# Macaron block on one core: routing by blocks of four tiles, units without rows first, and gates whose bias TensorE adds

## The chip, the cores and the metric

The kernel runs on one core of one Trainium2 chip. The metric is device microseconds of one execution. The engines are TensorE (PE in the rows; PEld is its weight load), VectorE (DVE), ScalarE (ACT), GpSimd (POOL) and SyncE (SP). Each has its own instruction stream; they meet at semaphores, and an instruction that waits holds up everything behind it on its engine.

## The reference

The input is 16 batches of 256 rows of 128 numbers, in fp32. Three stages follow one another, each adding to x:

```
x = x + 0.5 * ffn(layernorm(x))
x = x + retention(layernorm(x))
x = x + 0.5 * ffn(layernorm(x))

ffn(x):   shared = gelu(x @ w1.T + b1) @ w2.T + b2            # 512 inner columns
          top 2 of 8 experts by softmax(x @ router_w.T + router_b), weights made to sum to 1
          routed = sum over the 2 experts of weight * (same form with the expert's w1, b1, w2, b2)
          return shared + routed

retention(x), per batch, 16 heads, key width 8, value width 16:
          q, k = rotary(x @ Wq + bq), rotary(scaled(x @ Wk + bk));  v = x @ Wv + bv;  g = x @ Wg + bg
          qk = (q k^T) * mask;  qk = qk / max(|sum qk|, 1);  out = qk @ v
          out = (out - mean) / sqrt(var + 1e-5)     # per head
          return (silu(g) * out) @ Wo + bo
```

The biases are not zero. All is fp32; where TensorE multiplies wide operands, the kernel splits them into a high and a low part and makes three passes.

## The kernel before, in words

The 4096 rows are 32 tiles of 128. Four tiles are a block (8 blocks), eight tiles a quarter (4 quarters). A **layer** (one FFN) runs through units of 512 rows: 8 shared units, then 23 routed ones. The routed rows are gathered by expert: the routing chooses the experts of each tile, gives each row a place, and GpSimd scatters the normalised rows to these places in HBM (`scattered`); of the 23 units, 20 hold rows in the first layer and 19 in the second, the rest only padding. SyncE loads a unit's rows from there (`load_rows`, L421) in the order of a table that the unit tables (`unit_tables`, L319) make from the counts. Before the first load SyncE waits for all scatters and for all padding fills (L442, L443).

**Retention** works on one batch of 256 rows per round, `step(b)`, in 18 rounds, in a pipeline over three batches: in one round the projections of batch b, the scores and outputs of b-1, and the gating and output projection of b-2. The order in each engine's stream is written out by hand in `step` of the functions `tensor`, `scalar`, `vector` and `gpsimd`.

The places that the change touches in a round:

- TensorE's `values_and_gates(c)` (L982), for c = 0 and 1 (halves of 128 rows): three passes of 512 columns into `v_bank` (values in the first 256 columns, gates in the others), through `three_passes` (L61). It waits for `g_kept`, which VectorE counts when both halves of the bank are read.
- VectorE's `keep_values` (L1242) adds the values' bias (L1247) and the gates' bias (L1251, `r_g_raw`), 128x256 each.
- ScalarE's silu (L1186, `r_g_act<-r_g_raw`, 128x512) stands late in the round, behind the cast of the next x (L1114). It waits until VectorE has read the old contents of `g_act[p]`, that is, for `gated` of batch b-2.
- VectorE's `gated` (L1341), `normed * g_act[p]` of batch b-2, stands behind `masks(1, 2, b)` (L1229): the mask of the score pair that TensorE makes immediately ahead of `values_and_gates(1)`.

There are two buffers of `g_act`, p = b % 2, so batch b writes the buffer that `gated` of batch b-2 reads in the same round:

```
            if old:
                dve.wait_ge(s["normed_done"], b - 1)
                dve.wait_ge(s["g_done"], b - 1)
                ...
                dve.tensor_tensor(gated..., normed..., g_act[p]..., ALU.mult).then_inc(s["gated_done"], 1)
```

The **routing of layer 1** is laid into the retention rounds, by quarters: `HIDDEN = ((0, 6), (1, 10), (2, 14))` gives the quarter and its first round. In that round VectorE makes the statistics of eight tiles (`stats`); in the next ScalarE normalises rows (`act_rows`, L192, 4 tiles each, two blocks) and TensorE turns and routes the first block (`turn`, L202, `route`, L214; L206 in the rows is the turn); then the second block and the second copies; in round first+3 VectorE chooses (`choose_first`, `choose_second`), and ScalarE makes the tanh of the gate weights (L266) at its end, ahead of `keep_out(1)` (L1129); in round first+4 come places (`place`, L277, `place_rows`, L290), and GpSimd's scatters follow, four a round. The last quarter's statistics come after retention (L71 in the rows at the end), the rest of its routing in the first steps of layer 1. Odd rounds 1 to 11 also hold VectorE's `take_rows` (L1201): it adds the first layer's results to x for two further batches, and makes their statistics.

Of the kernel before, what the change touches and what calls it, by code (L numbers as in the profile page):

```python
# [94 lines left out]
def row_buffers(sb, sem, name):  # L95
# [10 lines left out]
    gates_done=QUARTERS, places_done=QUARTERS, scattered=16 * TOP * TILES, experts_done=1)  # L106
# [28 lines left out]
def routing_buffers(sb, sem, s):  # L135
# [11 lines left out]
        row_of=sb("row_of", [P, ROUTED_UNITS], I32), router_w=sb("router_w", [P, EXPERTS]),  # L147
# [13 lines left out]

class Routing:
# [6 lines left out]
    def stats(self, dve, chain, k):  # L169
        row_stats(dve, chain, self.t["x"], self.r["m"], quarter_tiles(k))  # L170

    def scale(self, pool, k):
        row_scale(pool, self.t, self.r["m"], quarter_tiles(k), self.f * QUARTERS + k + 1)
# [8 lines left out]
    def first_rows(self, dve, b):  # L182

        m = self.r["m"]
        dve.wait_ge(m["rstd_done"], self.f * QUARTERS + b // 2 + 1)
# [6 lines left out]
    def act_rows(self, act, b, copy, done):  # L192

        m = self.r["m"]
        act.wait_ge(m["shift_done"], self.f * QUARTERS + b // 2 + 1)
# [123 lines left out]
    def unit_tables(self, dve, chain):  # L319
# [37 lines left out]
        dve.tensor_copy(r["fill_row"][:, :], next_row[:, :]).then_inc(self.s["experts_done"], 1)  # L357
# [29 lines left out]
class Layer:  # L387


    def __init__(self, t, f):  # L390
        self.t, self.f, self.s, self.c, self.r = t, f, t["s"], t["c"], t["r"]
        self.routing = Routing(t, f)
        self.scattered, self.y_rows = t["scattered"][f], t["y_rows"][f]
        self.late = ((2, 0), (3, 3)) if f == 0 else ((3, 1),)
        self.tables_at = 5 if f == 0 else 3
# [4 lines left out]
    def sync(self, sp):  # L400
# [20 lines left out]
        def load_rows(u, p):  # L421
# [7 lines left out]
        need(sp, "experts_done", 1)  # L429
# [12 lines left out]
        need(sp, "scattered", 16 * TOP * TILES)  # L442
# [195 lines left out]
    def vector(self, dve, chain, between=None):  # L638
# [28 lines left out]
        def step(u, like):  # L667
            p = like % 2
            for quarter, first in self.late:
                if like == first:  # L670
                    routing.first_rows(dve, 2 * quarter)
                    routing.first_rows(dve, 2 * quarter + 1)
# [55 lines left out]
HIDDEN = ((0, 6), (1, 10), (2, 14))  # L728


def block_tiles(j):
    return slice(j * UT, (j + 1) * UT)
# [7 lines left out]
def retention_tables(sb, sem):  # L740
# [6 lines left out]
    for name in ("qk_hi", "qk_lo", "vg_hi", "vg_lo"):  # L747
        w[name] = sb(f"r_{name}", wide, F32R)
    w["m"] = row_buffers(sb, sem, "batch")
# [3 lines left out]
def retention(t, w, work_space, psum, sem, routing):  # L753
# [5 lines left out]
    value_mean, m = w["value_mean"], w["m"]  # L759
    sb = work_space  # L760
# [22 lines left out]
    g_raw = [sb(f"g_raw{p}", [P, CH, 2 * D]) for p in range(2)]  # L783
# [18 lines left out]
        "v_done", "v_kept", "g_kept", "g_done", "scored", "masked", "k_turned", "k_dec_done", "state_done",  # L802
# [20 lines left out]
    def prepare(dve, chain):  # L823
# [11 lines left out]
        chain.then(dve.tensor_copy(vg_hi[:, :], vg_raw[:, :]))  # L835
        dve.wait_ge(s["tables"], 16 * len(tables))
# [14 lines left out]
    def gpsimd(pool):  # L851
# [16 lines left out]
        def scatters(like, late):  # L868

            for quarter, first in HIDDEN[:-1]:  # L870
                at = like - first - 4
                if not 0 <= at < 4:
                    continue
                if at == 0:
                    rows = range(4) if late else ()
                else:
                    rows = range(4 * at + 2 * late, 4 * at + 2 * late + 2)
                for n in rows:
                    routing.scatter(pool, quarter, n // QT, n % QT)

        def step(b, like):
# [29 lines left out]
            scatters(like, 1)  # L911
            if 1 <= like <= BATCH:
# [3 lines left out]
            for quarter, first in HIDDEN:  # L916
                if like == first:
                    routing.scale(pool, quarter)
                    routing.ids(pool, quarter)
# [4 lines left out]
    def tensor(pe):  # L924
# [38 lines left out]
        def turn_heads(c, b):  # L963
# [3 lines left out]
            if c == 0:  # L967
                for quarter, first in HIDDEN:
                    if b in (first + 1, first + 2):
# [707 lines left out]
```

## Time and profile before

| what | value |
|---|---|
| median of 3 runs | 915.08 us (914.65 to 918.32) |
| profiled execution | 921.1 us, its span 919.3 us |
| mean granted TensorE clock | 0.869 |
| PE busy | 750.2 us, 82% of the span |
| DVE busy | 710.6 us, 77% |
| POOL busy | 525.1 us, 57% |
| ACT busy | 510.5 us, 56% |
| chain of waits, by engine | PE 52%, POOL 14%, DVE 13%, issue 12%, DMA 4%, ACT 3% |

In the trace the first layer reaches to about 290 us, retention from there to 660, the second layer from 666 to about 900; the rest adds and stores. A granted clock of 1.00 is 2.4 GHz, 0.50 is 1.2 GHz; a stretch between these held both. An idle time in brackets at the end of a row is that of the engine ahead of the instruction, with what released it.

### The profile page before, as it was taken

The numbers are of one execution on the slowest core, as the hardware profiler recorded it, in microseconds if no ns is written. First come the engines' busy times: TensorE is split into PE (matmuls) and PEld (weight loads), VectorE is DVE, ScalarE is ACT, GpSimd is POOL, SyncE is SP. The second block draws the span as 40 slices with busy tenths as digits, with TensorE's granted clock in tenths as the row PEclk, the third lists the DMA queues.
The fourth block names the chain that finished last, engine by engine and source line by source line (L and its number), as shares of the span: only waits on it lengthen the run. The fifth ranks groups of instructions, "written<-read, shape, count | busy, mean of one in ns | idle before, by whom it ended". The sixth has DMA issues, their size and how long they took to land.

```text
span 919.3 us, 16699 instructions
## 1 busy us (share of the span) xinstructions
PE 750.2 (82%) x4344; PEld 570.9 (62%) x4344; DVE 710.6 (77%) x1881; ACT 510.5 (56%) x1102; POOL 525.1 (57%) x541
## 2 busy tenths in 40 slices
PE   3688479999990898988997899879498799999940
PEld 3577358888870556655665566556376688888830
DVE  5888759999982588896776688665588799999934
ACT  2555258988970444453552446333364488989840
POOL 1777705666675254765544777576584316767670
PEclk9998879999995589997795799687589899999975
DMA  8011635565634000000000000000012545655519
GB/s 299 32 53 50 188 86 158 163 169 156 166 89 147 18 24 23 3 1 1 1 2 0 16 13 16 7 18 19 15 43 77 157 112 156 168 160 166 154 46 280
DMA packets 67850, 79.40 MB, mean 86 GB/s; under 512 B 8881, under 2 KB 49969, under 8 KB 67377
## 3 DMA queue, kind: packets, MB, share of 16 engines
q1 hardware_dynamic: 57808, 58.11, 22.5%
q0 software_dynamic: 9984, 20.60, 6.6%
q8 instruction: 27, 0.44, 0.2%
q14 instruction: 31, 0.25, 0.1%
HBM read 56.00 MB, written 28.00 MB: 91 GB/s over the span
## 4 chain that ended last, share of the span: by engine, by line
PE 52%; POOL 14%; DVE 13%; issue 12%; DMA 4%; ACT 3%; SPq 1%; POOLq 0%; DVEq 0%; ACTq 0%
PE m_bank L63 9%; PE m_bank L65 9%; PE m_bank L64 9%; POOL scattered L316 7%; PE r_score L944 5%; PE r_out L958 4%; POOL r_o_rstd L866 3%; POOL y_rows L474 2%; PE m_bank L527 2%; PE m_bank L536 2%; DVE r_probs L1229 2%; DVE m_h_lo L688 1%; DMA y_rows<-m_y,number 1%; DMA last_y<-y_rows 1%; PE r_turn L1064 1%
## 5 line engine op out<-in xcount | busy, mean ns | idle before, releaser
L474 POOL DMA_INDIRECT y_rows<-m_y,number x184 | 191.3, 1040 | 62.6 <-issue 62.0
L688 DVE TENSOR_TENSOR m_h_lo<-m_h,m_h_hi 128x512 fp32r<-128x512 f32 x248 | 171.6, 692 | 3.4
L606 ACT ACTIVATE m_h<-m_bank,bias_of 128x512 f32<-128x512 f32 x184 | 128.6, 699 | 42.6 <-PE m_bank L65 39.6
L678 DVE CAST m_h_hi<-m_h 128x512 fp32r<-128x512 f32 x248 | 111.7, 451 | 26.0 <-ACT m_h L606 25.4
L1229 DVE TENSOR_TENSOR r_probs<-r_score,r_mask 128x512 f32<-128x512 f32 x128 | 87.7, 687 | 47.5 <-PE r_score L944 46.3
L866 POOL TENSOR_TENSOR r_o_rstd<-r_o_var,r_power 128x16 f32<-128x16 f32 x32 | 93.1, 2910 | 47.6 <-DVE r_o_var L1268 47.4
L316 POOL DMA_INDIRECT scattered<-late_rows,place x64 | 68.0, 1063 | 32.5 <-issue 18.8
L63 PE MATMUL m_bank<-m_x_hi,m_w_hi 128*128 128x512 f32 x184 | 80.9, 440 | 2.8 <-DVE m_x_lo L647 2.8
L958 PE MATMUL r_out<-r_probs,r_values 128*32 128x128 f32 x1024 | 81.3, 317 | 0.0
L316 POOL DMA_INDIRECT scattered<-rows,place x64 | 65.6, 1025 | 24.7 <-issue 16.2
L65 PE MATMUL m_bank<-m_x_hi,m_w_lo 128*128 128x512 f32 x184 | 73.2, 398 | 0.0
L65 PE MATMUL m_bank<-m_h_hi,m_w_lo 128*128 128x512 f32 x184 | 73.1, 397 | 0.0
L606 ACT ACTIVATE m_h<-m_bank,sh_raw 128x512 f32<-128x512 f32 x64 | 44.0, 687 | 52.4 <-PE m_bank L65 52.2
L64 PE MATMUL m_bank<-m_x_lo,m_w_hi 128*128 128x512 f32 x184 | 73.0, 397 | 0.0
L63 PE MATMUL m_bank<-m_h_hi,m_w_hi 128*128 128x512 f32 x184 | 72.6, 395 | 0.0
L64 PE MATMUL m_bank<-m_h_lo,m_w_hi 128*128 128x512 f32 x184 | 71.6, 389 | 0.0
L958 PEld LDWEIGHTS r_out<-r_probs,r_values 128*32 128x32 f32 x1024 | 46.7, 123 | 27.9 <-issue 17.9
L662 DVE TENSOR_TENSOR m_w_lo<-m_w_raw,m_w_hi 128x512 fp32r<-128x512 f32 x92 | 62.8, 683 | 0.0
L580 ACT CAST m_w_hi<-m_w_raw 128x512 fp32r<-128x512 f32 x92 | 58.2, 633 | 0.0
L472 POOL TENSOR_TENSOR turn_row<-turn_row 1x1 f32 (+1 forms) x46 | 9.0, 196 | 85.9 <-DVE number L701 85.7
L623 ACT ACTIVATE m_y<-m_bank,tail_of 128x128 f32<-128x128 f32 x184 | 52.1, 372 | 10.1 <-issue 5.4
L944 PE MATMUL r_score<-r_spread_hi,r_keys_hi 32*128 32x512 f32 x128 | 37.6, 585 | 9.8 <-DVE r_probs L1229 8.1
(225 smaller groups left out, 1879.2 us busy)
## 6 DMA issues: line engine op xcount, KB each, us to landing
m_unit_rows<-scattered SPq DMA_DIRECT2D x46, 260.0 KB
m_w_raw<-in_experts SPq DMA_DIRECT2D x46, 258.5 KB
m_w_raw<-in_experts SPq DMA_DIRECT2D x46, 256.0 KB, 2.7
scattered<-in_padding SPq DMA_DIRECT2D x16, 260.0 KB
y_in<-y_rows SPq DMA_DIRECT2D x16, 256.0 KB, 3.9
last_y<-y_rows SPq DMA_DIRECT2D x8, 512.0 KB, 7.4
y_rows<-m_y,number POOLq DMA_INDIRECT x184
x<-in_x SPq DMA_DIRECT2D x4, 512.0 KB, 5.6
```

The lines of the kernel that those rows point to most:

```text
L63: pe.matmul(out, w_hi, x_hi, start=start, stop=False)
L64: pe.matmul(out, w_hi, x_lo, start=False, stop=False)
L65: return pe.matmul(out, w_lo, x_hi, start=False, stop=stop)
L316: pool.indirect_dma_start(self.scattered, bass.IndirectOffsetOnAxis(ap=self.r["place"][c][:, tile:tile + 1], axis=0), self.rows[k][c][:, j ...
L474: pool.indirect_dma_start(y_rows, bass.IndirectOffsetOnAxis(ap=number[p][:, j:j + 1], axis=0), c["y"][p][:, j, :], None).then_inc(s[f"y_se ...
L606: act.activation(c["h"][:, k, :], up_bank[k][:, :], ACT.Gelu_apprx_tanh, bias=bias).then_inc(s["gelu_done"], 1)
L678: dve.tensor_copy(c["h_hi"][:, p, k, :], c["h"][:, k, :]).then_inc(s["h_high"], 1)
L688: dve.tensor_tensor(c["h_lo"][:, p, k, :], c["h"][:, k, :], c["h_hi"][:, p, k, :].bitcast(F32), ALU.subtract).then_inc(s["h_split"], 1)
L866: pool.tensor_tensor(o_rstd[:, cols], o_var[:, cols], power[:, cols], ALU.pow).then_inc(s["rstd_done"], 1)
L944: last = pe.matmul(score_bank[h % 2][:, :, :], keys_part[q][rows, cols], spread_part[q][rows, :, cols], start=k == 0, stop=k == 2)
L958: last = pe.matmul(out_bank[c][quad:quad + 32, half, :], values[q][:, c, h // 2, h % 2, :], probs[:, c, h, :], start=c == 0 and h % 2 == 0 ...
L1229: dve.tensor_tensor(probs[:, c, 4 * g:4 * g + 4, :], score_bank[g % 2][:, :, :], mask[:, 4 * g:4 * g + 4, :], ALU.mult).then_inc(s["masked ...
```

## The change

Four edits:

1. **Gates.** TensorE adds the gates' bias: a fourth matmul of 256 columns, with K = 2 (a row of the bias' high part and one of its rest, against ones), behind the three passes. VectorE's addition L1251 and the buffers `g_raw` are gone. The silu is made from PSUM in two halves of 128x256: `gate_act(0)` stands right ahead of the cast of the keys, `gate_act(1)` where the silu was. `g_kept`, which TensorE waits for before it writes the bank again, is now counted by the silu, and TensorE also waits for `v_kept`.
2. **Routing by blocks.** Block j (0 to 6) has its statistics in round 4+2j, ScalarE's first copy in 5+2j and second in 6+2j, both in front of the round, and the turn and route in 6+2j (j up to 5). Quarters are chosen in rounds 8, 12 and 16; tanh and places follow in 9, 13 and 17, the tanh now in front of ScalarE's round. Scatters begin in round 9. After retention only the last block's statistics are left; the unit tables of layer 1 come one unit step earlier (step 2).
3. **Unit order.** The table of unit numbers is reversed, so that the units without rows come first.
4. **What loads wait for.** A unit without rows waits for the unit tables alone, a unit with rows also for GpSimd's signal behind the last scatter (`wait_of`, `units_ready`); SyncE's wait for all scatters is gone, that for all fills stays.

```
-const[:, C_UNIT:...] = np.arange(ROUTED_UNITS)
+const[:, C_UNIT:...] = np.arange(ROUTED_UNITS)[::-1]
...
+            ready = sp.value_load(r["wait_of"][0:1, bass.ds(u, 1)], min_val=1, max_val=4)
+            sp.wait_ge(s["units_ready"], ready)
             sp.dma_start(c["unit_rows"][p][:, :, :], scattered[bass.ds(first, UNIT), :]
...
-        need(sp, "scattered", 16 * TOP * TILES)
         need(sp, "filled", 16 * EXPERTS)
...
     def send_units(self, pool):
+        self.need(pool, "scattered", 16 * TOP * TILES)
+        self.need(pool, "units_ready", 1)
+        pool.memset(t["ready"][:, :], 0.0).then_inc(s["units_ready"], 1)
...
-        self.late = ((2, 0), (3, 3)) if f == 0 else ((3, 1),)
-        self.tables_at = 5 if f == 0 else 3
+        self.late = ((2, 0), (3, 3)) if f == 0 else ((3, 0),)
+        self.tables_at = 5 if f == 0 else 2
...
-HIDDEN = ((0, 6), (1, 10), (2, 14))
+def event(like, first):
+    b = (like - first) // 2
+    return b if (like - first) % 2 == 0 and 0 <= b < BLOCKS - 1 else None
+def stats_block(like):
+    return event(like, 4)
+def rows_block(like):
+    return event(like, 5)
+def turn_block(like):
+    b = event(like, 6)
+    return b if b is not None and b < BLOCKS - 2 else None
+def choose_quarter(like):
+    return like // 4 - 2 if like in (8, 12, 16) else None
+def place_quarter(like):
+    return like // 4 - 2 if like in (9, 13, 17) else None
...
                 wait_past(pe, s["g_kept"], CH * b + c)
+                wait_past(pe, s["v_kept"], CH * b + c)
...
+                for k, (x_part, w_part) in enumerate(((x_hi, vg_hi), (x_lo, vg_hi), (x_hi, vg_lo))):
+                    pe.matmul(v_bank..., x_part[:, cols], w_part[:, :], start=k == 0, stop=False, ...)
+                pe.matmul(v_bank[:, 1, :], pair_ones[:, :], g_bias[:, :], start=False, stop=True,
+                          skip_group_check=True).then_inc(s["v_done"], 1)
...
+        def gate_act(c, b, p):
+            act.wait_ge(s["v_kept"], CH * b + c + 1)
+            if c == 0:
+                wait_past(act, s["gated_done"], b - 1)
+            act.activation(g_act[p][:, c, :], v_bank[:, 1, :], ACT.Silu).then_inc(s["g_kept"], 1)
...
             if like < BATCH:
+                gate_act(0, b, p)
                 act.wait_ge(s["keys_done"], b + 1)
                 act.copy(keys_hi[p][:, :], keys[p][:, :]).then_inc(s["keys_high"], 1)
...
-                act.wait_ge(s["g_kept"], CH * (b + 1))
-                wait_past(act, s["gated_done"], b - 1)
-                act.activation(g_act[p][:, :, :], g_raw[p][:, :, :], ACT.Silu).then_inc(s["g_done"], 1)
+                gate_act(1, b, p)
...
-            dve.tensor_tensor(g_raw[p][:, c, :], v_bank[:, 1, :], vg_bias[:, 2 * D:], ALU.add
-                              ).then_inc(s["g_kept"], 1)
...
-            route[1].stats(dve, chain, 3)
+            route[1].stats(dve, chain, block_tiles(BLOCKS - 1))
```

ScalarE, one round with a turned block to keep (`x_t_all`), from the cast of q to the silu; before:

```order
L1158 CAST r_q_hi<-r_q_all 128x256
L1122 ACTIVATE r_spread_hi<-r_q_all,const 128x256 x4
L212 COPY x_t_all<-r_heads 128x512
L1165 CAST r_keys_hi<-r_keys 128x256
L1129 COPY r_out_turned<-r_out 128x256
L1122 ACTIVATE r_spread_lo<-r_q_lo,const 128x256 x4
L1136 COPY r_heads<-r_heads 128x256
L1176 COPY r_y_turned<-r_turn 128x512
L1144 ACTIVATE r_squares<-r_heads 128x256
L1107 ACTIVATE r_xn<-x,batch_shift,batch_rstd 128x128 x2
L1114 CAST r_x_hi<-r_turn 128x256
L1186 ACTIVATE r_g_act<-r_g_raw 128x512
```

and now:

```order
L1214 CAST r_q_hi<-r_q_all 128x256
L1168 ACTIVATE r_spread_hi<-r_q_all,const 128x256 x4
L220 COPY x_t_all<-r_heads 128x512
L1176 ACTIVATE r_g_act<-r_v 128x256
L1221 CAST r_keys_hi<-r_keys 128x256
L1182 COPY r_out_turned<-r_out 128x256
L1168 ACTIVATE r_spread_lo<-r_q_lo,const 128x256 x4
L1189 COPY r_heads<-r_heads 128x256
L1232 COPY r_y_turned<-r_turn 128x512
L1197 ACTIVATE r_squares<-r_heads 128x256
L1153 ACTIVATE r_xn<-x,batch_shift,batch_rstd 128x128 x2
L1160 CAST r_x_hi<-r_turn 128x256
```

The first half of the silu now stands ahead of the cast of the keys, the copies for the turned heads and the low part of the spread queries; the second half follows the last row, where the whole silu was.

TensorE, middle of a round, the score pair of heads 8 to 11 of the second half (`r_score`), then the second half of values and gates (`r_v`); before:

```order
L958 MATMUL r_out<-r_probs,r_values 32x128 x4
L944 MATMUL r_score<-r_spread_hi,r_keys_hi 128x512 x2
L944 MATMUL r_score<-r_spread_lo,r_keys_hi 128x512 x2
L944 MATMUL r_score<-r_spread_hi,r_keys_lo 128x512 x2
L63 MATMUL r_v<-r_vg_hi,r_x_hi 128x512
L64 MATMUL r_v<-r_vg_lo,r_x_hi 128x512
L65 MATMUL r_v<-r_vg_hi,r_x_lo 128x512
L974 MATMUL r_heads<-ident,r_out_turned 128x128 x2
L954 MATMUL r_out<-r_q_dec,r_state 128x128
```

and now:

```order
L1002 MATMUL r_out<-r_probs,r_values 32x128 x4
L988 MATMUL r_score<-r_spread_hi,r_keys_hi 128x512 x2
L988 MATMUL r_score<-r_spread_lo,r_keys_hi 128x512 x2
L988 MATMUL r_score<-r_spread_hi,r_keys_lo 128x512 x2
L1032 MATMUL r_v<-r_vg_hi,r_x_hi 128x512
L1032 MATMUL r_v<-r_vg_hi,r_x_lo 128x512
L1032 MATMUL r_v<-r_vg_lo,r_x_hi 128x512
L1034 MATMUL r_v<-r_g_bias,r_pair_ones 128x256
L1017 MATMUL r_heads<-ident,r_out_turned 128x128 x2
L998 MATMUL r_out<-r_q_dec,r_state 128x128
```

The place of the projection is the same, directly behind the scores; the bias matmul is added. (L63 to L65 were the lines of a helper.)

VectorE, end of retention, from `gated` of the last batch to the statistics; before:

```order
L258 TENSOR_TENSOR both<-chosen 128x64
L260 TENSOR_TENSOR apart<-top 128x8
L1376 TENSOR_TENSOR x<-r_v,r_x_plus 128x256
L272 TENSOR_SCALAR late_rows_0<-turned_apart 128x8
L274 TENSOR_SCALAR late_rows_1<-turned_apart 128x8
L295 TENSOR_TENSOR before<-r_heads,next_row 128x64
L297 TENSOR_TENSOR next_row<-next_row,r_heads 128x8
L299 TENSOR_TENSOR score<-before,chosen 128x64
L300 TENSOR_REDUCE place<-score 128x8
L299 TENSOR_TENSOR score<-before,chosen 128x64
L300 TENSOR_REDUCE place<-score 128x8
L71 BN_STATS m_stats<-x 128x6 x8
```

and now:

```order
L1367 TENSOR_TENSOR r_normed<-r_heads,r_factor 128x512
L1384 TENSOR_TENSOR r_gated<-r_normed,r_g_act 128x512
L1417 TENSOR_TENSOR x<-r_v,r_x_plus 128x256
L71 BN_STATS m_stats<-x 128x6 x4
L75 TENSOR_TENSOR m_diff<-m_stats 128x4
L76 TENSOR_TENSOR m_minus_mean<-m_stats 128x4
L77 TENSOR_TENSOR m_var<-m_stats 128x4
L78 TENSOR_TENSOR m_diff<-m_diff 128x4
L80 SCALAR_TENSOR_TENSOR m_var<-m_var,m_diff 128x4
L81 TENSOR_SCALAR m_minus_mean<-m_minus_mean 128x4
L82 TENSOR_SCALAR m_var<-m_var 128x4
L660 TENSOR_TENSOR m_x_lo<-x_t_all,m_x_hi 128x512
```

The rest of choosing and placing stands ahead of the last round's work, and four tiles instead of eight have their statistics behind the last x.

## Rows read from the trace of the kernel before

**Rows 1.** Stretches: span, busy us and instructions of each engine, PEclk, DMA share, GB/s

```profile
389.44:407.49 18.05, 15.64 (x139) 10.42 (x143) 16.88 (x49) 8.39 (x22) 10.34 (x11) 1.00 0.00 1
...
426.28:452.41 26.13, 25.13 (x157) 17.67 (x157) 16.12 (x47) 10.36 (x28) 11.83 (x11) 0.68 0.00 1
...
579.65:599.80 20.15, 20.10 (x93) 13.22 (x95) 12.35 (x36) 5.55 (x14) 7.37 (x7) 0.50 0.01 1
...
407.49:649.00 241.51, 212.03 (x1521) 144.17 (x1521) 169.76 (x492) 104.01 (x262) 144.20 (x130) 0.79 0.03 9
```

**Rows 2.** Timeline, PE, round 5: start us, us, line, out<-in, [idle before <-releaser]

```profile
390.72 0.50 PE L944 MATMUL r_score<-r_spread_hi,r_keys_hi 32*128 32x512 f32 x2 [0.71 <-DVE r_probs L1229]
...
393.97 0.39 PE L944 MATMUL r_score<-r_spread_hi,r_keys_lo 32*128 32x512 f32 x2
...
394.29 0.50 PE L63 MATMUL r_v<-r_vg_hi,r_x_hi 128*128 128x512 f32 x1
...
394.86 0.39 PE L65 MATMUL r_v<-r_vg_hi,r_x_lo 128*128 128x512 f32 x1
...
399.27 1.16 PE L1092 MATMUL r_v<-r_o_raw,r_y_turned 128*128 128x128 f32 x8
...
401.92 0.30 PE L996 MATMUL r_turn<-ident,r_keys 128*128 128x128 f32 x1 [1.49 <-issue]
```

**Rows 3.** Timeline, DVE and ACT, the same round

```profile
389.65 0.42 DVE L1251 TENSOR_TENSOR r_g_raw<-r_v,r_vg_bias 128x256 f32<-128x256 f32 x1
...
389.98 0.68 DVE L1229 TENSOR_TENSOR r_probs<-r_score,r_mask 128x512 f32<-128x512 f32 x1
...
394.40 0.69 DVE L1229 TENSOR_TENSOR r_probs<-r_score,r_mask 128x512 f32<-128x512 f32 x1
...
395.26 0.63 DVE L1341 TENSOR_TENSOR r_gated<-r_normed,r_g_act 128x512 f32<-128x512 f32 x1
...
397.37 0.42 ACT L1144 ACTIVATE r_squares<-r_heads 128x256 f32<-128x256 f32 x1
...
399.08 0.63 ACT L1186 ACTIVATE r_g_act<-r_g_raw 128x512 f32<-128x512 f32 x1
```

**Rows 4.** Waits of PE, 407.49:649.00: waited for: us, times, longest

```profile
PE r_heads L206 <- ACT rows L198: 7.1, 2, 4.2
...
PE r_heads L974 <- ACT r_out_turned L1129: 6.3, 6, 2.3
...
PE r_heads L206 <- ACT late_rows L198: 4.7, 1, 4.7
```

**Rows 5.** Timeline, ACT and PE, around the tanh of one quarter

```profile
579.13 0.21 ACT L266 ACTIVATE turned_apart<-apart 128x8 f32<-128x8 f32 x1 [1.83 <-DVE apart L260]
...
579.65 0.69 PE L974 MATMUL r_heads<-ident,r_out_turned 128*128 128x128 f32 x2 [2.29 <-ACT r_out_turned L1129]
```

**Rows 6.** Timeline, ACT, round 0

```profile
309.04 1.28 ACT L1186 ACT_TABLE_LOAD   x1
```

**Rows 7.** Timeline, DVE and PE, end of retention

```profile
660.01 0.42 DVE L1376 TENSOR_TENSOR x<-r_v,r_x_plus 128x256 f32<-128x256 f32 x1 [0.91 <-PE r_v L1092]
...
663.09 1.64 DVE L71 BATCH_NORM_STATS2 m_stats<-x 128x6 f32<-128x128 f32 x8
...
665.69 0.68 DVE L647 TENSOR_TENSOR m_x_lo<-x_t_all,m_x_hi 128x512 fp32r<-128x512 f32 x1
...
666.43 0.79 PE L63 MATMUL m_bank<-m_x_hi,sh_hi 128*128 128x512 f32 x1 [4.74 <-DVE m_x_lo L647]
```

**Rows 8.** Timeline, PE, layer 1, shared to routed units

```profile
728.64 0.66 PE L527 MATMUL m_bank<-ident,m_unit_rows 128*128 128x128 f32 x4 [3.48 <-DMA m_unit_rows<-scattered]
...
730.70 0.80 PE L63 MATMUL m_bank<-m_x_hi,m_w_hi 128*128 128x512 f32 x1 [1.40 <-DVE m_x_lo L647]
```

**Rows 9.** Timeline, PE, layer 0, same junction

```profile
119.53 1.12 PE L527 MATMUL m_bank<-ident,m_unit_rows 128*128 128x128 f32 x4 [15.22 <-DMA m_unit_rows<-scattered]
```

**Rows 10.** DMA queues, 114:115: packets, MB, share of 16 engines

```profile
q1 hardware_dynamic: 12, 0.02, 5.7%
```

More of the change, by code:

```diff
@@ L868, in scatters @@
         def scatters(like, late):
[L870 to L879, printed above, removed]
+            quarter, at = (like - 9) // 4, (like - 9) % 4
+            if like < 9 or quarter > 1:
+                rows = ()
+            elif at == 0:
+                rows = range(4) if late else ()
+            else:
+                rows = range(4 * at + 2 * late, 4 * at + 2 * late + 2)
+            for n in rows:
+                routing.scatter(pool, quarter, n // QT, n % QT)
         def step(b, like):
@@ L1037, in step @@
                 outputs(0, 8, b, q)
-                for quarter, first in HIDDEN:
-                    if b in (first + 1, first + 2):
-                        routing.route(pe, 2 * quarter + b - first - 1, route_bank)
+                if turn_block(b) is not None:
+                    routing.route(pe, turn_block(b), route_bank)
                 pe.wait_ge(s["k_dec_done"], b)
@@ L1058, in step @@
                 outputs(1, 0, b, q)
+            if not mid and place_quarter(like) is not None:
+                pe.wait_ge(s["heads_kept"], (b - 1) * CH)
+                routing.place(pe, place_quarter(like), route_bank)
             if old:
@@ L1150, in step @@
                 square(1, b - 1, p)
-            for quarter, first in HIDDEN:
-                if like == first + 1:
-                    routing.act_rows(act, 2 * quarter, 0, t["s"]["rows_first"])
+            if place_quarter(like) is not None:
+                routing.tanh(act, place_quarter(like))
+            if rows_block(like) is not None:
+                routing.act_rows(act, rows_block(like), 0, t["s"]["rows_first"])
+            if rows_block(like - 1) is not None:
+                routing.act_rows(act, rows_block(like - 1), 1, t["s"]["rows_second"])
             if like < BATCH:
@@ L1359, in step @@
                 take_rows(block_in(like))
[L1360 to L1364 removed]
+            if stats_block(like) is not None:
+                routing.stats(dve, chain, block_tiles(stats_block(like)))
+            if choose_quarter(like) is not None:
+                routing.choose_first(dve, chain, choose_quarter(like))
             if like + 1 < BATCH:
@@ L1369, in step @@
                 variance(0, 2 * b - 1, q, b)
-            for quarter, first in HIDDEN:
-                if like == first + 3:
-                    routing.choose_second(dve, chain, quarter)
+            if choose_quarter(like) is not None:
+                routing.choose_second(dve, chain, choose_quarter(like))
             if old:
```

127 lines of the change are left out of this document (61 added, 66 removed).

## The prediction

> **What bounds the kernel now.** I read the page first (time, busy shares, chain of waits), then PE's waits and clock over the retention rounds, then one undisturbed round on three engines, then the junctions of the stages. The chain of waits runs over PE for half of the span, so PE's in-order stream is the first suspect. The stretches [rows 1] say how it stands in retention: in a clean round of 18.05 us PE works 15.64 us at full clock, DVE 16.88, ACT 8.39 and POOL 10.34. PE's few idle times are short: 0.71 us for a mask and 1.49 us before the next round [rows 2]. So a round is a tight loop of PE and DVE in which ACT has room, but only as long as nobody waits for ACT. Over 407.49 to 649.00 the granted clock is 0.79 on average; as the clock has two levels, 1.00 and 0.50, that is 2 x 0.21 x 241.51 = 101.4 us at half rate. What PE loses in that stretch is waits and clock.
>
> PE's waits there [rows 4] name the routing: 7.1 and 4.7 us in which the turn waits for ACT's rows, and 6.3 us for the copy of the turned heads, which stands behind the tanh that waits for DVE [rows 5]. At the end of retention PE waits 4.74 us [rows 7], in layer 1 before the first routed unit 3.48 and 1.40 us [rows 8], in layer 0 at the same place 15.22 us [rows 9].
>
> **A. The gates, in the rounds.** The diff's two waits close a loop that was open before. PE's second projection waits for `g_kept`, which the first half of the silu now counts; that silu waits for `gated` of the same round, because it writes the buffer which `gated` reads; `gated` stands on DVE behind the mask of the score pair that PE makes immediately ahead of the projection. So PE must finish the scores, then wait for mask, reciprocal, `gated` and half a silu, one after another. In the clean round [rows 2, 3]: the scores end at 393.97 + 0.39 = 394.36, the mask starts at 394.40, `gated` runs from 395.26 to 395.89. The silu of 128x256 I take at 0.42 us, as ScalarE's operation of that shape at 397.37. It ends at 396.31; with a handover of some 0.05 us on each side (the mask's start lies 0.04 behind the scores) PE goes on at 396.4 instead of 394.29: a wait of 2.1 us, estimated, between 1.8 (if the pipelined ends come sooner) and 2.6 (if ACT is behind). It comes in each round with a `gated` and a new batch, 2 to 15: 14 rounds.
>
> Beside it, per round: the removed addition L1251 gives 0.33 us where PE waits for a mask (390.72), for the next mask starts 389.98 - 389.65 later than it would; the second addition lies beside PE's work. The two bias matmuls of 256 columns: two of 512 columns step by 394.86 - 394.29 = 0.57, 0.28 each, so half of that, 0.14, for each, together 0.28; from below 0, if a pass of two rows were free, which no row shows. The Trainium skill ("TensorE: Matmul & The Clock Gate", "Why this matters for your kernels") says that a single matmul over 32 of the 128 rows takes as long as a full one; by that the upper end holds, and the trace of before, which has no so small K, can't show it. The output projection writes the bank whose gates the second half of the silu reads: 399.08 + 0.42 = 399.50 against its start at 399.27, some 0.3 with the handover [rows 2, 3]. Together 2.1 - 0.33 + 0.28 + 0.3 = 2.35 us in a round.
>
> In the five rounds with `take_rows` among the 14 (3, 5, 7, 9, 11) PE has a cover: it waits 1.49 us anyway, for DVE, which is the longer engine there [rows 1, 2]. DVE's delay is what counts: its second `values` wait for PE until about 397.5, some 1.2 us later than they began, less 0.33 for the addition that went: 0.9 us. So A = 9 x 2.35 + 5 x 0.9 = +25.7 us. What stands behind the waiting silu on ACT (keys, turned heads, low queries) is wanted by PE only behind the second projection or in the next round, so I cost it at nothing; if it is late, the 2.6 covers it.
>
> **B. Routing in the rounds.** The rows' copies now stand one round ahead of the turn, and the tanh at the front of a round whose choice was made in the round before. The 7.1 + 4.7 us go, and of the 6.3 us I take 4, the two waits behind a tanh (the longest 2.29 [rows 5]); the others are short and stay. B = -15.8 us. POOL's scatters and scales, moved between rounds, lie in its free time: it works 144.20 of 241.51 us [rows 1].
>
> **C. The clock.** The stretch 426.28 to 452.41 (clock 0.68) and the clean round hold nearly the same work: 25.13 - 15.64 = 9.49 us more of PE, some 2.5 of it for the 18 more matmuls. That makes 7.0 us for 2 x 0.32 x 26.13 = 16.7 us at half rate: 0.42 us lost for one at half rate. The half rate begins at waits: the one of 2.29 us is followed by 20.15 us at 0.50 [rows 1, 5], that of 1.49 by none in its round [rows 1, 2]. The old triggers go with B, and 14 waits of 2.1 us come, which is between those two. If each brought 17 us, that would be 237 us; if none did, 0. I take the middle, 118 against 101.4: C = 17 x 0.42 = +7.1. Its ends are the rivals 1 and 2.
>
> **D. Start and junctions.** In round 0 the table load of 1.28 us [rows 6] comes with the first half of the silu and so ahead of the cast of the keys, with the pipeline still empty: +1.3 (0 if the keys aren't waited for). At the end of retention the last x is there at 660.43; the statistics to the split take 665.69 - 663.09 = 2.60, of four tiles instead of eight 0.82 less, and 0.74 lead from there to PE: 660.43 + 1.78 + 0.74 = 662.95 against 666.43 [rows 7]: -3.5 (0 if the choice, which moves into rounds 16 and 17, delays x as much). In layer 1 the tables, fills and first loads come a unit step earlier, the first units need no scatter: of 3.48 + 1.40 I take -3.5 [rows 8]; ends 0 and -4.9. In layer 0 the padding fills still move just before the wait ends (q1 at 114 to 115 [rows 10]), and SyncE still waits for them, so units without rows can't start before: 0, with -1 as the far end, of the 15.22 [rows 9].
>
> **Sum.** 25.7 - 15.8 + 7.1 + 1.3 - 3.5 - 3.5 = +11.3 on the profiled execution's 921.1 (span 919.3 and 1.8 around it): 932.4. That execution lies 6.0 above the median of 915.08; so 926.4, say 926. With a third of C's way to either end (39 us at half rate, 17 us), A's bounds (-4 to +7) and the ends of D, which can't all fall on one side, the forecast's own range is 908 to 944.
>
> **Rivals.**
> 1. The clock holds, and the change is faster. The waits of 2.1 us don't bring PE down, as 1.49 did not. With a quarter of the falls (59 us at half rate) C is -42 x 0.42 = -17.8 instead of +7.1: 926 - 25 = 901; with none -42.6, 876. It decides from about 91 us at half rate downwards, where the sum is zero (11.3 / 0.42 = 27 us below my 118). For it: every release in B removes a wait that was longer. Against: 2.29 is near 2.1, and it brought 20 us.
> 2. Every wait brings a fall. Three quarters (177 us) give 76 x 0.42 = +32, thus 951; all of them 976. For it: the loop comes once in a round, so that PE never runs a round through. Against: the 1.49.
> 3. The routing's waits move and don't go. Rounds 8, 12 and 16 now hold statistics, choice and a turn at once on DVE, which already bounds rounds; then B is near 0: 942.
> 4. The gate loop does not close as I read it, because `gated` runs earlier than the order says. I give it no chance of its own: the order on DVE is fixed and both waits stand in the code; it would be about 900 and lies in rival 1's stretch.
>
> **How the numbers follow.** Forecast 0.5, rival 1 0.25, rival 2 0.15, rival 3 0.1. Less than 0.5% (910.5 to 919.7) can't be told from no change here. Faster: 0.24 of rival 1, 0.07 from the forecast's lower end, 0.02 of rival 3: 0.33. Same: 0.10 of the forecast, 0.01 and 0.02: 0.13. Slower: 0.33, 0.15 and 0.06: 0.54. The range leaves the far halves of rivals 1 and 2 out: 892 to 955.
>
> **What would show it.** A, right: in rounds 2 to 15 PE waits about 2 us ahead of the second `r_v`, released by ACT's `r_g_act`, and this waits for DVE's `r_gated`; wrong: no such wait, or one under 1.5. B: no wait at the turn for ACT's rows, none of 2 us behind a tanh. C: the granted clock of the retention stretch, near 0.78; over 0.85 means rival 1, under 0.68 rival 2. D: the first matmul of layer 1 2.5 us behind the last x, no wait before its first routed unit, and still about 15 us in layer 0. If PE's wait is there but the rounds without `take_rows` are no longer than 17 us, then something else had been the bound, and my sum is wrong.

## The result, and the profile after

The changed kernel takes 927.74 us (median of 4 runs, 924.70 to 932.76) against 914.87 for the kernel before: a ratio of 1.0139, with an interval of 1.0087 to 1.0190. Forecast were 926 and a range of 892 to 955. The profiled execution took 932.76 us, its span is 930.9, 11.6 more than before; both profiled executions lie some 5 or 6 us above the medians. Times here and below are medians of fast executions; one slow one of the run without the bias matmul and two of the new gates alone with three buffers are left out.

The first parts of the page, after: busy times, then the two rows of the 40 slices that show TensorE and its clock, then the chain by engine. Behind them the row of PE before.

```profile
PE 760.5 (82%) x4376; PEld 572.9 (62%) x4376; DVE 706.7 (76%) x1880; ACT 511.4 (55%) x1122; POOL 526.9 (57%) x551
...
PE   3698479999990888888888888888778999999950
...
PEclk9988879999995589899896889778677999999975
...
PE 63%; DVE 15%; issue 8%; POOL 4%; DMA 4%; ACT 4%; SPq 2%; POOLq 0%; DVEq 0%; ACTq 0%
```

```profile
PE   3688479999990898988997899879498799999940
```

Before, the row of PE in retention (slices 14 to 28) mixes sevens, eights and nines; now it is eights throughout, as a small wait in every round would make it. Rounds 2 to 14 are measured from the cast of q in round 2 to that in round 15; the view of stretches, first before, then after:

```profile
338.29:613.22 274.93, 240.80 (x1815) 163.02 (x1815) 213.72 (x614) 124.21 (x313) 164.03 (x147) 0.85 0.02 8
```

```profile
342.52:632.34 289.82, 252.76 (x1866) 166.64 (x1868) 208.77 (x608) 126.96 (x336) 162.96 (x157) 0.85 0.03 9
```

The 13 rounds grew by 14.9 us; DVE works 5 us less in them, and the clock is the same 0.85. These sums hide two halves. Rounds 2 to 5, in which the kernel before holds no routing, and rounds 6 to 14, first before, then after:

```profile
338.29:407.49 69.20, 62.32 (x544) 41.68 (x548) 61.57 (x167) 33.56 (x85) 42.69 (x37) 1.00 0.03 9
407.49:613.22 205.73, 178.48 (x1275) 121.35 (x1275) 152.15 (x448) 90.65 (x229) 121.34 (x111) 0.80 0.02 8
```

```profile
342.52:425.81 83.29, 72.07 (x555) 47.44 (x553) 61.92 (x170) 36.04 (x97) 41.03 (x39) 0.90 0.02 8
425.81:632.34 206.53, 180.69 (x1313) 119.20 (x1315) 146.85 (x439) 90.92 (x240) 121.93 (x119) 0.83 0.03 9
```

Rounds 2 to 5 are 14.1 us longer, and their clock fell from 1.00 to 0.90; rounds 6 to 14 are 0.8 longer, and theirs rose from 0.80 to 0.83. PE's waits in the 13 rounds, after (what it waited for: us, times, longest):

```profile
PE r_v L1032 <- ACT r_g_act L1176: 27.2, 13, 2.3
PE r_score L988 <- DVE r_probs L1276: 4.7, 12, 1.4
PE r_v L1140 <- issue: 2.7, 12, 0.2
```

The first line is new; the waits for ACT's rows and turned heads [rows 4] are gone. One round on three engines, PE, DVE and ACT from the same timeline (start, duration, idle time before):

```profile
389.06 0.39 PE L988 MATMUL r_score<-r_spread_hi,r_keys_lo 32*128 32x512 f32 x2
391.50 0.50 PE L1032 MATMUL r_v<-r_vg_hi,r_x_hi 128*128 128x512 f32 x1 [2.06 <-ACT r_g_act L1176]
...
389.48 0.69 DVE L1276 TENSOR_TENSOR r_probs<-r_score,r_mask 128x512 f32<-128x512 f32 x1
390.09 0.34 DVE L1379 RECIPROCAL r_inverse<-r_clipped 128x32 f32<-128x32 f32 x1
390.35 0.63 DVE L1384 TENSOR_TENSOR r_gated<-r_normed,r_g_act 128x512 f32<-128x512 f32 x1
...
391.07 0.38 ACT L1176 ACTIVATE r_g_act<-r_v 128x256 f32<-128x256 f32 x1 [4.62 <-DVE r_gated L1384]
```

This is the loop, link by link: the scores end at 389.45, the mask starts at 389.48, `gated` at 390.35, the half silu at 391.07, and PE goes on at 391.50. ACT, which had room, stood 4.62 us in front of the silu.

Outside the rounds: in round 0 PE waits 2.12 us for the half silu with its table load. At the end of retention, and at the two junctions, after:

```profile
679.70 0.43 DVE L1417 TENSOR_TENSOR x<-r_v,r_x_plus 128x256 f32<-128x256 f32 x1 [3.96 <-PE r_v L1140]
680.16 0.87 DVE L71 BATCH_NORM_STATS2 m_stats<-x 128x6 f32<-128x128 f32 x4
682.70 0.80 PE L63 MATMUL m_bank<-m_x_hi,sh_hi 128*128 128x512 f32 x1 [3.04 <-DVE m_x_lo L660]
...
742.76 0.60 PE L540 MATMUL m_bank<-ident,m_unit_rows 128*128 128x128 f32 x4
745.07 0.49 PE L63 MATMUL m_bank<-m_x_hi,m_w_hi 128*128 128x512 f32 x1 [1.70 <-DVE m_x_lo L660]
...
121.29 1.11 PE L540 MATMUL m_bank<-ident,m_unit_rows 128*128 128x128 f32 x4 [15.66 <-DMA m_unit_rows<-scattered]
```

From the last x to layer 1's first matmul it is 2.6 us instead of 6.0 [rows 7]; the wait for rows in layer 1 is gone, 3.48 before [rows 8]; the one in layer 0 stays, 15.66 against 15.22 [rows 9].

### The profile page after: what moved, and what is told of

It is laid out like the page before. It is cut to its first block, busy times and chain, and to the rows that moved or that the text cites. A ratio compares the mean times of both kernels' runs of the same rounds, so it can differ in the third digit from the quotient of the medians.

```text
span 930.9 us, 16994 instructions
## 1 busy us (share of the span) xinstructions
PE 760.5 (82%) x4376; PEld 572.9 (62%) x4376; DVE 706.7 (76%) x1880; ACT 511.4 (55%) x1122; POOL 526.9 (57%) x551
## 4 chain that ended last, share of the span: by engine, by line
PE 63%; DVE 15%; issue 8%; POOL 4%; DMA 4%; ACT 4%; SPq 2%; POOLq 0%; DVEq 0%; ACTq 0%
PE m_bank L63 11%; PE m_bank L65 10%; PE m_bank L64 10%; PE r_out L1002 6%; PE r_score L988 5%; POOL y_rows L487 3%; PE m_bank L549 2%; PE r_v L1032 2%; PE m_bank L540 2%; DVE r_probs L1276 2%; PE r_v L1140 2%; PE r_turn L1112 2%; PE r_out L998 1%; PE r_heads L1017 1%; DMA y_rows<-m_y,number 1%
## 5 line engine op out<-in xcount | busy, mean ns | idle before, releaser
L487 POOL DMA_INDIRECT y_rows<-m_y,number x184 | 197.3, 1072 | 59.4 <-issue 58.1
L1002 PE MATMUL r_out<-r_probs,r_values 128*32 128x128 f32 x1024 | 86.8, 326 | 0.0
L63 PE MATMUL m_bank<-m_x_hi,m_w_hi 128*128 128x512 f32 x184 | 80.5, 438 | 3.1 <-DVE m_x_lo L660 3.1
L65 PE MATMUL m_bank<-m_x_hi,m_w_lo 128*128 128x512 f32 x184 | 73.1, 397 | 0.0
L65 PE MATMUL m_bank<-m_h_hi,m_w_lo 128*128 128x512 f32 x184 | 72.8, 396 | 0.0
L63 PE MATMUL m_bank<-m_h_hi,m_w_hi 128*128 128x512 f32 x184 | 72.5, 394 | 0.0
L1002 PEld LDWEIGHTS r_out<-r_probs,r_values 128*32 128x32 f32 x1024 | 49.2, 126 | 30.3 <-issue 22.6
L636 ACT ACTIVATE m_y<-m_bank,tail_of 128x128 f32<-128x128 f32 x184 | 52.2, 372 | 10.6 <-issue 9.0
L1176 ACT ACTIVATE r_g_act<-r_v 128x256 f32<-128x256 f32 x32 | 12.3, 385 | 70.8 <-DVE r_gated L1384 70.8
```

Source lines behind the costliest of these rows:

```text
L63: pe.matmul(out, w_hi, x_hi, start=start, stop=False)
L65: return pe.matmul(out, w_lo, x_hi, start=False, stop=stop)
L487: pool.indirect_dma_start(y_rows, bass.IndirectOffsetOnAxis(ap=number[p][:, j:j + 1], axis=0), c["y"][p][:, j, :], None).then_inc(s[f"y_se ...
L1002: last = pe.matmul(out_bank[c][quad:quad + 32, half, :], values[q][:, c, h // 2, h % 2, :], probs[:, c, h, :], start=c == 0 and h % 2 == 0 ...
```

## The experiments

**Opening the loop.** A third buffer for the gates, in the changed kernel:

```
-    g_act = [... for p in range(2)]
+    g_act = [... for p in range(3)]
-                wait_past(act, s["gated_done"], b - 1)
-            act.activation(g_act[p][:, c, :], ...
+                wait_past(act, s["gated_done"], b - 2)
+            act.activation(g_act[b % 3][:, c, :], ...
-                                  g_act[p][:, :, :] ...          # gated
+                                  g_act[(b - 2) % 3][:, :, :] ...
```

> The changed kernel with a third buffer for the gates: the first half of the silu then waits for gated of one batch earlier, which was done in the round before. Theory (the closed loop costs the time): the 14 waits of about 2.06 us ahead of the second projection go; with the 29 us of waits go their short falls of the clock, and the kernel lands at 890 to 900, below the kernel before (915). Rival (the wait only stands where PE would otherwise wait for DVE's masks or for the next round): PE's waits move to the scores or to the turn of the keys, and the time stays above 915.

Measured: 878.32 us, 0.9601 of the kernel before (0.9558 to 0.9643). The gain is larger than the theory allowed: 49 us below the changed kernel. Stretches of a round and of rounds 2 to 14:

```profile
373.58:390.86 17.28, 16.11 (x141) 10.66 (x145) 15.21 (x45) 9.91 (x26) 12.24 (x11) 1.00 0.01 2
339.21:582.93 243.72, 228.27 (x1863) 152.81 (x1857) 209.02 (x608) 128.30 (x336) 168.01 (x156) 0.96 0.03 10
```

The same round in the changed kernel:

```profile
384.43:405.25 20.82, 17.70 (x141) 11.65 (x145) 15.23 (x45) 9.78 (x27) 10.77 (x11) 0.92 0.01 2
```

It has the same 141 matmuls, is 3.54 us longer and was granted 0.92 of the clock instead of 1.00. A wait of 2.06 can't make 3.54; the clock must carry a share. The next run measures it.

**Filling the wait.** The changed kernel with its closed loop, and eight matmuls without a reader ahead of the second projection in rounds 2 to 15:

```
+            if new and mid and old:
+                pe.wait_ge(s["k_dec_done"], b)
+                pe.wait_ge(s["sum_clipped"], b)
+                for k in range(8):
+                    pe.matmul(turn_bank[:, :], x_hi[:, 0:P], vg_hi[:, :], start=True, stop=True)
             if new:
                 values_and_gates(1)
```

> The changed kernel as it is (two buffers, the loop closed), but TensorE fills its wait ahead of the second projection in rounds 2 to 15 with eight matmuls of 512 columns whose result nobody reads (eight steps of 0.23 us, 1.9 of the 2.06 us). The wait's time is the same, only the idle time is gone. Theory (of the 50 us between this kernel and the one with three buffers some 29 are the waits themselves and the rest the clock, which falls for 3.4 us and more behind each idle wait): the half rate in rounds 3 to 6 goes, and the kernel lands at 903 to 912. Rival (the clock's falls come from something else in these rounds, or cost nothing): no change, 924 to 932.

Measured: 895.57 us (0.9778, 0.9730 to 0.9826), lower than either theory said. A kernel with 112 matmuls more, and otherwise the same, is 32 us faster. Its wait is filled (timeline of one round, PE and ACT): the projection follows the half silu as closely as with the wait (383.52 + 0.38 = 383.90, then 383.96), so the fillers delay nothing there. Rounds 2 to 14 (view of stretches) ran at nearly the full clock:

```profile
381.83 2.13 PE L1099 MATMUL r_turn<-r_vg_hi,r_x_hi 128*128 128x512 f32 x8
383.52 0.38 ACT L1181 ACTIVATE r_g_act<-r_v 128x256 f32<-128x256 f32 x1 [4.41 <-DVE r_gated L1389]
383.96 0.50 PE L1032 MATMUL r_v<-r_vg_hi,r_x_hi 128*128 128x512 f32 x1
```

```profile
339.06:599.53 260.47, 248.01 (x1967) 167.73 (x1961) 209.43 (x608) 126.36 (x335) 161.20 (x156) 0.99 0.03 10
```

This pair gives the price of the clock. "At half rate" means at the lower of the two levels, 0.50: a stretch of granted clock c holds 2 x (1 - c) of its length. The rounds differ by 289.82 - 260.47 = 29.4 us; at half rate were 2 x 0.15 x 289.82 = 87 us in the one, 2 x 0.01 x 260.47 = 5 in the other; so 0.36 us lost for each us at half rate. The loop itself then costs 260.47 - 243.72 = 16.8 against the run with three buffers, and some 22 once that run's 20 us at half rate are allowed for ((20 - 5) x 0.36): 1.7 us a round. The clock is printed to two decimals, so each of these times at half rate is uncertain by some 3 us; summed round by round they are 85 and 7, and the price 0.38.

Rounds 2 to 5 show it most plainly. Filled:

```profile
339.06:415.25 76.19, 72.84 (x584) 48.52 (x574) 61.29 (x170) 36.06 (x96) 39.55 (x38) 1.00 0.03 8
```

Before they took 69.20 us (with three buffers 69.22), with the loop and its wait filled 76.19, with the loop and its wait idle 83.29: 7.0 us for the loop and 7.1 for the clock.

**A shorter loop.** The changed kernel, two buffers, `gated` moved up on DVE:

```
                 dve.tensor_tensor(normed...).then_inc(s["normed_done"], 1)
+            if old:
+                ... gated, word for word ...
             if mid:
                 dve.wait_ge(s["state_done"], b)
                 ...
                 masks(1, 2, b)
                 ...
-            if old:
-                ... gated ...
```

> The changed kernel with its two buffers for the gates, but gated stands on DVE directly behind normed, ahead of the state and of the mask of heads 8 to 11. The loop then no longer passes over that mask: by the rows of the run with three buffers (normed ends 0.5 us ahead of the scores) the wait ahead of the second projection falls from 2.06 to about 0.6 us, and it still comes in each of the 14 rounds. Theory (each wait costs itself and, at 2 us, a short fall of the clock, which a wait of 0.6 us doesn't bring): 14 x 0.6 = 8 above the run with three buffers, 882 to 892, and no half rate in rounds 3 to 6. Rival (any wait in that place brings the falls): 895 to 910, with 3.4 us at half rate in each of these rounds.

Measured: 894.19 us (0.9761, 0.9717 to 0.9806). The wait is there, and shorter than 2.06, though not the 0.6 that was worked out (waits of PE in rounds 2 to 14, then their stretch):

```profile
PE r_v L1032 <- ACT r_g_act L1176: 11.2, 13, 1.4
```

```profile
339.26:598.75 259.49, 237.55 (x1863) 157.92 (x1858) 211.66 (x608) 126.53 (x336) 161.68 (x157) 0.91 0.03 10
```

That is 0.86 us a time, and the clock is 0.91: between the open loop's 0.96 and the closed one's 0.85. Of rounds 3 to 6 one held half rate; in the changed kernel, with the wait of 2.06, all four did. So neither theory holds in full: a wait of 0.86 doesn't always bring a fall, and isn't always without one.

**The two halves of the change apart.** The changed kernel with the gates of before; the kernel before with the new gates alone; and that with three buffers. The edits are those of the diff, each half taken back.

> The changed kernel with the gates of before: routing by blocks, the order of units and what loads wait for stay. Theory (the gates alone made it slower, the routing's part gained about 16 in the rounds and 7 at the junctions): 888 to 898. Rival (routing by blocks gives little, because three pieces of work meet in rounds 8, 12 and 16): 908 to 918.

> The kernel before with the new gates alone (two buffers). Theory: the waits of 2.06 us in 14 rounds, less what the removed addition gives, on top of the kernel before: 935 to 945. Rival (the loop costs little by itself, and it is the routing by blocks that lengthens rounds): 915 to 922.

> The kernel before with the new gates alone and a third buffer for them. Theory (bias by TensorE and silu from PSUM are worth about nothing once the loop is open: -0.33 + 0.28 + 0.3 us in a round): 912 to 920. Rival (DVE is the tight engine of the rounds, and 32 additions of 0.42 us less are worth more): 900 to 910.

Measured: 880.37 (0.9613, 0.9567 to 0.9659), 943.02 (1.0289, 1.0241 to 1.0336) and 907.53 (0.9899, 0.9861 to 0.9937). Rounds 2 to 14 of each, in this order:

```profile
336.46:586.21 249.75, 228.46 (x1837) 154.92 (x1831) 215.82 (x634) 127.57 (x323) 167.72 (x156) 0.92 0.03 10
```

```profile
339.57:634.77 295.20, 247.01 (x1841) 163.19 (x1831) 207.28 (x587) 123.12 (x327) 154.24 (x146) 0.88 0.02 7
```

```profile
339.88:601.66 261.78, 231.89 (x1844) 154.69 (x1842) 206.31 (x587) 124.33 (x326) 161.83 (x146) 0.92 0.03 8
```

The theories that the gates made the kernel slower and the rest made it faster hold, the second with more than was worked out: -34.5 us for everything but the gates, +28.2 for the gates alone, measured against the 914.87. But -34.5 + 28.2 is -6.3, and the whole change measured +12.9. The missing 19 us can be laid to the clock: routing by blocks alone lifts it from 0.85 to 0.92, the gates alone to 0.88, and both together leave it at 0.85. Against the sum of the two that is some 58 us more at half rate, 21 us at 0.36; no run held the clock to test it. With the old gates the changed kernel takes 880.37, with the new ones and three buffers 878.32: these can't be told apart, so there the new gates gain nothing even with the loop open. The gates alone with three buffers are 7 us faster than the kernel before, where the theory had them neutral and the rival saw a gain from DVE. By the price it is the clock again: their rounds are 274.93 - 261.78 = 13.2 us shorter, and 41 us less at half rate are worth 14.6 of it. Why the clock is higher there isn't shown.

**The bias matmuls.** The run with three buffers without the matmul of K = 2; it leaves the gates' bias out.

```
-                pe.matmul(v_bank[:, 1, :], pair_ones[:, :], g_bias[:, :], start=False, stop=True, ...)
```

> The changed kernel with three buffers and without the two matmuls of the gates' bias in a round: the bias of the gates is left out of the computation. By the run with three buffers the step from the last projection pass over the bias matmul to the next matmul is 0.26 us longer than without it. Theory (it is PE's time in full, K = 2 or not): 32 x 0.26 = 8 us less than with it where PE bounds the round, about half of that counting the rounds that DVE bounds: 870 to 875. Rival (the small matmul hides in PE's waits): 876 to 880.

Measured: 876.66 us (0.9601, 0.9543 to 0.9658), which can't be told from the 878.32 with it. In the traces a clean round without `take_rows` (round 4) is 16.81 instead of 17.28 us, one with it (round 5) 17.57 both times: the 0.5 us show where PE bounds the round and vanish where DVE does, and the whole is too little to be measured. The 0.26 us that were expected for each of the two matmuls was a misreading. From the third projection pass to the next matmul, in rounds 2 to 6, it is some 0.5 us with and without the bias matmul where scores follow (starts of one round: 388.31 to 388.81 with three buffers, 387.39 to 387.88 here), and 0.64 against 0.24 where the turned heads follow (392.07 to 392.71 in the changed kernel, 378.72 to 378.96 here): the first costs nothing, the second 0.4.

**The order of units, the tables, the fills.** All in the changed kernel with three buffers:

```
-    const[:, C_UNIT:...] = np.arange(ROUTED_UNITS)[::-1]
+    const[:, C_UNIT:...] = np.arange(ROUTED_UNITS)
```

> The changed kernel with three buffers and the table of units forward again, so that units with rows come first and wait for GpSimd's signal behind the last scatter. Theory (in layer 0 nothing hangs on the order, as SyncE waits for the fills, which land with the last scatter; in layer 1 the scatters are done long before the first load): no change, 876 to 882, PE's wait before layer 0's first routed unit 15 to 16.5 us. Rival (units without rows first is what took the 3.5 us wait in layer 1 away): 880 to 886, with a wait for the rows there.

```
-        self.tables_at = 5 if f == 0 else 2
+        self.tables_at = 5 if f == 0 else 3
```

> The changed kernel with three buffers, and layer 1's unit tables in step 3 again as in the kernel before, everything else as changed. Theory (it is the earlier tables that took away the wait before layer 1's first routed unit): PE waits there again for the rows, 2 to 4 us, 880 to 883. Rival (the statistics of one block less, or the loads that no longer wait for scatters, took it away): no wait for rows there, 876 to 880.

```
-        need(sp, "filled", 16 * EXPERTS)           # SyncE, ahead of the first rows
...
         self.need(pool, "scattered", 16 * TOP * TILES)
+        self.need(pool, "filled", 16 * EXPERTS)    # GpSimd, ahead of its signal
```

> The changed kernel with three buffers, and SyncE's wait for all padding fills moved to GpSimd's signal, which only units with rows wait for. Theory (it is this wait that keeps units without rows from starting: their loads can be issued when the last fill is, at 113.3, instead of 117.7): PE's wait of 15.2 us before layer 0's first routed unit becomes some 11, and the kernel gains about 4 us on the run with three buffers, 873 to 875; if the loads queue behind the fills in the DMA queues, less. Rival (the rows' loads come as late as before, and PE waits again at the first unit with rows): no gain, 877 to 880.

Measured: 877.76 (0.9609, 0.9557 to 0.9661), 884.02 (0.9645, 0.9590 to 0.9700) and 878.71 (0.9592, 0.9549 to 0.9636); none can be told from the run with three buffers. Neither the order nor the tables brought the wait in layer 1 back: with rows first, and with the tables in step 3, PE waits only 1.72 and 1.4 us there for its split, and not for rows. What these runs share, against the kernel before, is that the last places are made one unit step earlier, so that the last scatter starts some 46 or 47 us after the stage's first matmul instead of 54. Before, the loads waited for that scatter (GpSimd's last, then SyncE's first load of rows):

```profile
720.32 0.99 POOL L316 DMA_INDIRECT scattered<-late_rows,place  x1 [0.30 <-issue]
...
725.57 6.34 SPq L426 DMA_DIRECT2D m_unit_rows<-scattered  x3
```

No run took the earlier places alone away, so this last step is read from the traces, not tested. The fills' wait was real: without it PE waits 12.39 us in layer 0, where 15.24 stood with three buffers and 11 was expected, but the time doesn't show it.

```profile
117.98 1.11 PE L540 MATMUL m_bank<-ident,m_unit_rows 128*128 128x128 f32 x4 [12.39 <-DMA m_unit_rows<-scattered]
```

**Filling other waits.** Towards a version that beats both kernels: three buffers, and the longest single waits of retention filled with matmuls of constants.

```
+            if like == 2:                        # 10 in round 0, 9 here, 6 in round 16, 7 + 20 in round 17, 10 behind it
+                pe.wait_ge(s["masked"], (b - 1) * CH * HEAD_GROUPS)
+                for k in range(9):
+                    pe.matmul(score_bank[0]..., vg_hi[:, 0:P], vg_hi[:, :], start=True, stop=True)
```

> The changed kernel with three buffers, and TensorE's longest remaining waits in retention filled with matmuls of constants that nobody reads, 0.1 to 0.6 us less of them than the wait is long: 10 in round 0 (a wait of 2.72 us there), 9 at the start of round 2 (2.49), 6 in round 16 (1.70), 7 and 20 in round 17 (1.89 and 5.22), 10 behind it (3.03). Theory (idle waits bring the clock down, and some 0.38 us are lost for one at half rate): the stretches at half rate that follow these waits, 10.2, 6.8, 13.7 and the busy part of 17.1 us, go, and the kernel gains up to 15 us on the run with three buffers: 862 to 870. Rival (what saved the clock in the closed loop's wait was its coming in each round; single waits cost little, or the fillers delay real work): 874 to 882.

> The same, and SyncE's wait for all padding fills moved to GpSimd's signal behind the last scatter. Theory (two gains that touch different stages add up): some 2 us less than the run before this one, 860 to 868. Rival (the earlier start in layer 0 is lost again at the first unit with rows): the same as the run before this one within 1 us.

Measured: 871.70 (0.9517, 0.9473 to 0.9560) and 873.93 (0.9527, 0.9478 to 0.9575). The first lies some 7 us below the run with three buffers, half of what was hoped, outside both stretches named; the intervals just touch. From the cast of q in round 15 to layer 1's first matmul, three buffers alone and with the fillers:

```profile
582.93:629.01 46.08, 33.10 (x250) 22.20 (x251) 30.16 (x94) 16.42 (x39) 34.13 (x31) 0.73 0.06 20
```

```profile
581.90:622.26 40.36, 36.04 (x293) 25.12 (x293) 30.16 (x94) 16.44 (x39) 34.15 (x31) 1.00 0.06 21
```

There 5.7 us were won, for 2 x 0.27 x 46.08 = 25 us less at half rate: 0.23 a us, so the price of 0.36 is not the same everywhere. The fills' signal added nothing to it: PE's wait in layer 0 fell to 10.6 us, and the median is 2 us higher, within the intervals. These two runs hold the same retention code, yet in their traces rounds 2 to 14 took 245.21 us at a clock of 0.96 and 248.84 at 0.92: so far can single traces of one code lie apart. The best version found is that of the fillers, 871.70 us; without useless work it is the one with three buffers, 878.32, with its neighbours that can't be told from it.

## Why the prediction was right, and where it was not

The time (926 against 927.74) and the sign came out, and so did the mechanism of A. B and C each missed by more than 5 us, in opposite directions: that the sum came within 2 us is luck. Term by term, for rounds 2 to 14, with 0.36 us lost for each us at half rate; the prediction's terms are those for the same 13 rounds:

| term | predicted | measured | from |
|---|---|---|---|
| A, gates: loop, bias, addition | +23.4 | 22.0 + 1.4 = +23.4 | filled wait against three buffers; three buffers against old gates: -6.0, and 20 us less at half rate |
| B, routing's waits | -15.8 | -9.9 | old gates against before: -25.2, and 42.5 us less at half rate |
| C, clock | +7.1 | +1.6 | 87.0 us at half rate against 82.5 |
| sum | +14.7 | +15.1 | the rounds grew by 14.9 |

That the measured terms add up is no proof of them: they are differences along one chain of runs, and the price comes from its last pair, so the sum is the growth of 14.9 by construction (15.1 by rounding). By the rounding of the clock each term is uncertain by about 1 us, and each rests on one trace a run.

- **A** held, link by link: 2.06 us of wait where 2.1 was worked out, 14 times, released by `r_g_act`, which waits for `r_gated`. What stands behind the silu on ACT cost nothing. In rounds 2 to 5, at full clock, A was to be 2 x 2.35 + 2 x 0.9 = 6.5 us; the filled wait gives 7.0. The silu took 0.38 instead of 0.42, the two bias matmuls 0 and 0.4 instead of 0.14 each. The Trainium skill ("TensorE: Matmul & The Clock Gate", "Why this matters for your kernels") puts a single matmul of 32 rows at the time of one of 128; the trace has two rows, and there neither step is the 0.12 us by which passes of 256 columns over 128 rows follow one another (401.65 to 401.77).
- **B** was mis-sized. The waits named are gone from the view, but PE waits more for masks instead: 10.5 us in the run with the old gates against 6.4 before, by the views of waits of rounds 2 to 14, and 8.7 against 7.9 at the turn of the keys. That is 4.9 of the 5.9 us that are missing. It fits the third rival, to one third: work that leaves ACT's path meets on DVE's; no run separates this.
- **C** was mis-sized the other way. All 13 rounds of the changed kernel hold some half rate, as rival 2 had it, but mostly little: 0.92 in a round of 20.82 us is 3.3 us, where 17 or none had been weighed. Nor did the prediction ask where the falls would lie. Rounds 2 to 5, which had run at 1.00, fell to 0.90, 2 x 0.10 x 83.29 = 16.7 us at half rate; in the later stretch for which it forecast 0.78 (here 425.81 to 668.05) the clock rose from 0.79 to 0.82. The two misses, 5.9 and 5.5, cancel; with one of them alone the forecast would have been some 6 us off.
- **C's price** was 0.42; the pair of runs gives 0.36 over 13 rounds and 7.1 / 16.7 = 0.43 in rounds 2 to 5.
- **D**: at the end -3.4 (predicted -3.5); in layer 1 -3.48 + 0.30 = -3.2 (-3.5), but not for the reason given: that the first units need no scatter changed nothing; layer 0 stays (0). The rounds 0 and 1 are 1.3 us longer (+1.3). The rest of the span's 11.6 is layer 0, which no edit reaches before its junction: 3.0 longer, with some 8 us more at half rate; and layer 1, 4.7 shorter, the wait among it.
- **Rival 1** asked what the kernel would be if the clock held through the waits: 876 to 901. The filled wait is that case, and gave 895.57.

## What to carry to other kernels

When a producer's buffer release is put into an engine's path, follow the release to where the consumer stands in its own stream: here one buffer too few closed a loop through three engines, and a third one was worth 49 us. Price an idle wait of TensorE with the clock that it costs, which here came to as much as the wait itself (7.1 against 7.0 us in rounds 2 to 5), and look for it in the granted clock of the same round with and without the wait. Two halves of a change can share a resource, here, as far as the accounts go, the clock: their effects apart (-34.5 and +28.2) did not add up to the whole (+12.9).

## What the runs showed of the hardware that was not expected

Useless matmuls in a wait made the kernel faster: 112 of 512 columns, 895.57 against 927.74 us, with the granted clock of rounds 2 to 14 at 0.99 instead of 0.85. In the changed kernel a wait of 2.06 us once in a round came with some 3.3 us at half rate in each of rounds 3 to 6; waits of 0.86 us did in one of these four. The same wait doesn't always bring a fall: in the kernel before with the new gates alone (two buffers) round 2 has it and kept the full clock.

```profile
346.22 0.50 PE L998 MATMUL r_v<-r_vg_hi,r_x_hi 128*128 128x512 f32 x1 [2.06 <-ACT r_g_act L1143]
```

```profile
339.57:358.50 18.93, 15.94 (x141) 10.50 (x135) 13.16 (x34) 8.24 (x23) 7.98 (x8) 1.00 0.00 1
```

A matmul of two rows and 256 columns cost PE nothing ahead of one kind of matmul (some 0.5 us of step with and without it) and 0.4 us ahead of another.
